# First attention of a transformer block on eight cores: heads one by one against query chunks with four heads side by side

## The chip, the cores and the metric

One Trainium2 chip with eight NeuronCores on two dies. Every core runs the same program: the first attention is computed whole on each of them, the second attention and the experts for the core's own 256 rows. The metric is the device time of the slowest core in microseconds. Engines are named as in the profile: PE (TensorE), PEld (its weight loads), DVE (VectorE), ACT (ScalarE), POOL (GpSimd) and SP (SyncE, whose queue issues the DMAs).

## The reference

x has shape (1, 2048, 256). The part that the change touches is the first attention with 16 heads of 16 columns, causal over 2048 tokens:

```python
qkv = (x @ w_qkv).reshape(B, T, 3, NH, HD)          # x normalised; D = 256, NH = 16, HD = 16
q, k = rotary_apply(q, cos, sin), rotary_apply(k, cos, sin)
scores = einsum('bhqd,bhkd->bhqk', q, k) / sqrt(HD)
attn = softmax(where(causal, scores, -inf))
out = einsum('bhqk,bhkd->bhqd', attn, v) @ w_o
x = x + layernorm(out)
```

Then follow a second attention (16 heads, 4 key/value heads of 128), a router and eight experts, each with its norms and residuals. They are not touched.

## The kernel before, in words

Products that need full precision are made from two fp32r halves, a high and a low one (`three_products`). A head's score product has 64 rows for that (q high and low against k high and low) and two more rows for the negated row maximum against ones, so that the exponential needs no bias.

`stage_front` goes through four chunks of 512 tokens: layer norm, transposes, projection to q, k and v, rotation (`rotate` on DVE, `add` on POOL), the split in high and low part, and stores to the DRAM tensor `qk_a`; values stay in SBUF as `V_all`. POOL clears the stacks meanwhile.

`stage_attention_a` then takes the 16 heads one after another. Each head's q and k come back from `qk_a` to one of three stacks Qst and Kst of 128 rows by 2048 columns (`load`, L689 and L690). Two passes run side by side, one head apart:

- the bounds: 40 score pieces a head of queries by keys (`piece`, L765) go to a ring of three PSUM banks, and DVE takes each row's maximum (L889, and L886 with the addition of `bar_later` on the diagonal). The maxima are turned on PE, split in two and written by DMA into the head's Q stack (L698, L700).
- the softmax: 10 slots a head, each of four key tiles by 512 queries (`scores`, L799, keys by queries), exponentials on ACT in instructions of two banks (L857), on the diagonal a bound and a multiplication with 0 or 1 on POOL (L737, L739), and the product with the values (`values`, L819), whose four key tiles go to four groups of 32 columns of PE; DVE adds the groups after a turn (L779, L916).

The order on PE comes from `attention_a_plan`: in each slot the two halves of the scores, the values of two slots before and four or five ring steps between them. Every engine works through its instructions in the order written; semaphores tie them.

With the last head, `OutputRows` starts on chunk 0 of the output: normalise (POOL), turn, project with w_o, and two layer norms. `stage_middle` goes on with chunks 1 to 3 and projects keys and values of the second attention.

## Time and profile before

| | us |
|---|---|
| median of 2 runs | 1073.81 (1072.90 to 1074.73) |
| the profiled execution | 1074.8 |
| its span, slowest core | 1073.0 |
| PE busy | 932.8 |
| DVE busy | 742.4 |
| ACT busy | 585.4 |
| POOL busy | 414.1 |

The span is 1.8 us shorter than the time of the same execution. Spans of the eight cores lie between 1067.6 and 1073.0 us. Busy time of PE is modelled: matmuls overlap, so the pitch from start to start in the timeline tells more than the mean of one.

### The profile page before, as it was taken

Reading aid. Unit: us, or ns where it says so; the run is one execution under the profiler, and the core shown is the slowest. Engines: PE = TensorE matmul, PEld = TensorE weight load, DVE = VectorE, ACT = ScalarE, POOL = GpSimd, SP = SyncE. Lnnn points to the kernel's source line nnn. Section 1 sums busy time; section 2 is a strip of 40 time slices with the busy share of each in tenths; the row PEclk is TensorE's granted clock in tenths of the full one; section 3 lists DMA queues with packets and bytes.
Section 4 is the critical chain, followed back from the end, with each engine's and each line's share of the span. In section 5 each row is a group of like instructions: output and inputs, shape, how many; then the busy total and the mean of one; then the engine's idle time right before and its main releaser. Section 6 shows DMA issues by size and latency. Waiting matters only on the chain. (4 is left out here: it accounts for less than half of the span.)

```text
span 1073.0 us, 16689 instructions; the slowest of 8 cores (1067.6 to 1073.0 us)
## 1 busy us (share of the span) xinstructions
PE 932.8 (87%) x5836; PEld 664.5 (62%) x5836; DVE 742.4 (69%) x1843; ACT 585.4 (55%) x951; POOL 414.1 (39%) x408
## 2 busy tenths in 40 slices
PE   4924499999999999999998866796999999679997
PEld 3812265555555555565554455684777777579997
DVE  4844588888878888888884377667555565366775
ACT  3520066666666666666667634584544443456664
POOL 5840035545444445554543435592200000034442
PEclk9965599999999999999999969898999999789999
DMA  5651101100000001100001034114100000264410
GB/s 167 181 187 53 52 1 40 40 35 34 34 35 36 35 40 41 40 38 36 33 17 50 2 93 114 53 26 138 46 2 1 1 1 1 97 212 188 171 55 11
DMA packets 17731, 65.38 MB, mean 61 GB/s; under 512 B 3056, under 2 KB 4464, under 8 KB 14576
## 3 DMA queue, kind: packets, MB, share of 16 engines
q1 hardware_dynamic: 17648, 64.31, 18.3%
q8 instruction: 47, 0.77, 0.3%
q14 instruction: 36, 0.29, 0.1%
HBM read 54.86 MB, written 8.65 MB: 59 GB/s over the span
## 5 line engine op out<-in xcount | busy, mean ns | idle before, releaser
L857 ACT ACTIVATE p_a<-ps_aa 128x1024 f32<-128x1024 f32 x320 | 284.4, 938 | 202.3 <-PE ps_aa L799 200.0
L889 DVE TENSOR_REDUCE mxp_a<-ring_aa 128x1 f32<-128x512 f32 x384 | 249.8, 685 | 40.1 <-PE ring_aa L765 38.5
L765 PE MATMUL ring_aa<-Kst,Qst 128*128 128x512 f32 (+2 forms) x640 | 235.2, 420 | 35.9 <-DMA Kst<-qk_a 35.5
L765 PEld LDWEIGHTS ring_aa<-Kst,Qst 128*128 128x128 f32 x640 | 123.6, 196 | 170.4 <-DVE mxp_a L889 81.7
L737 POOL TENSOR_SCALAR p_a<-p_a 128x256 f32<-128x256 f32 x128 | 108.3, 846 | 297.0 <-ACT p_a L857 297.0
L799 PE MATMUL ps_aa<-Qst,Kst 128*128 128x512 f32 (+1 forms) x640 | 192.4, 383 | 13.7 <-DMA Qst<-nmT_lo_a 13.3
L886 DVE CUSTOM_DVE_ANT_0 ring_aa<-ring_aa,bar_later 128x128 f32<-128x128 f32 (+3 forms) x256 | 125.4, 500 | 61.5 <-PE ring_aa L765 57.2
L819 PE MATMUL po_aa<-p_a,Vh 128*32 128x512 f32 (+3 forms) x1408 | 155.8, 506 | 3.5 <-POOL p_a L739 2.8
L799 PEld LDWEIGHTS ps_aa<-Qst,Kst 128*128 128x128 f32 x640 | 110.9, 190 | 33.1 <-DMA Qst<-nmT_lo_a 13.6
L739 POOL TENSOR_TENSOR p_a<-p_a,keep_causal 128x256 f32<-128x256 f32 x128 | 94.1, 735 | 10.7
L1453 PEld LDWEIGHTS b_po<-V_b,b_pT 128*128 128x128 f32 x576 | 73.3, 191 | 34.8 <-issue 33.4
L1649 POOL TENSOR_TENSOR e_w_lo<-spare,e_w_hi 128x768 fp32r<-128x768 f32 x10 | 19.4, 1942 | 169.9 <-ACT e_w_hi L1720 169.9
L1418 PE MATMUL b_ps<-K_b,O_then_Q 128*128 128x512 f32 (+1 forms) x160 | 76.1, 561 | 8.1 <-PEq L1033 8.1
L1453 PE MATMUL b_po<-V_b,b_pT 128*128 128x128 f32 x576 | 78.2, 276 | 3.9 <-DVE b_o L1574 3.8
L1547 DVE TENSOR_REDUCE b_mx<-b_ps 128x1 f32<-128x512 f32 (+1 forms) x80 | 50.9, 636 | 42.3 <-PE b_ps L1418 25.8
L819 PEld LDWEIGHTS po_aa<-p_a,Vh 128*32 128x32 f32 x1408 | 39.3, 108 | 48.8 <-issue 29.4
L98 PE MATMUL e_ph<-e_hT_hi,e_w_lo 128*128 128x256 f32 x224 | 63.8, 285 | 0.0
L97 PE MATMUL e_ph<-e_hT_hi,e_w_hi 128*128 128x256 f32 x224 | 63.7, 284 | 0.0
L99 PE MATMUL e_ph<-e_hT_lo,e_w_hi 128*128 128x256 f32 x224 | 63.4, 283 | 0.0
L1508 ACT ACTIVATE b_pT<-b_pt 128x512 f32<-128x512 f32 (+1 forms) x40 | 23.0, 574 | 72.7 <-PE b_pt L1442 72.7
L1501 ACT ACTIVATE b_p<-b_ps,b_bias 128x512 f32<-128x512 f32 (+1 forms) x80 | 50.9, 643 | 17.0 <-DVE b_bias L1555 16.8
L1649 POOL TENSOR_TENSOR e_w_lo<-e_w,e_w_hi 128x768 fp32r<-128x768 f32 x18 | 33.6, 1869 | 47.3 <-ACT e_w_hi L1720 47.3
(228 smaller groups left out, 1716.7 us busy)
## 6 DMA issues: line engine op xcount, KB each, us to landing
e_w<-in_w_experts SPq DMA_DIRECT2D x5, 2688.0 KB, 11.0
Qst<-qk_a SPq DMA_DIRECT2D x32, 256.0 KB
Kst<-qk_a SPq DMA_DIRECT2D x32, 256.0 KB
spare<-in_w_experts SPq DMA_DIRECT2D x3, 2688.0 KB, 11.6
qk_a<-fr_r_hi SPq DMA_DIRECT2D x16, 256.0 KB, 4.3
qk_a<-fr_r_lo SPq DMA_DIRECT2D x16, 256.0 KB, 4.1
O_then_Q<-in_x SPq DMA_DIRECT2D x4, 512.0 KB, 10.5
spare<-in_x SPq DMA_DIRECT2D x4, 512.0 KB, 6.4
```

Of the source, the lines that this page charges most:

```text
L97: nc.tensor.matmul(out, w_hi, x_hi, start=first, stop=False, skip_group_check=True)
L98: nc.tensor.matmul(out, w_lo, x_hi, start=False, stop=False, skip_group_check=True)
L737: nc.gpsimd.tensor_scalar(e, e, LIMIT, None, ALU.min).then_inc(bounded, 1)
L739: nc.gpsimd.tensor_tensor(e, e, core.keep_causal[:], ALU.mult).then_inc(masked, 1)
L765: nc.tensor.matmul(bank[:, 0:wide], Q[b][:, i * P:(i + 1) * P], K[b][:, c * CH:c * CH + wide], start=True, stop=True, skip_group_check=Tru ...
L799: last = nc.tensor.matmul(ps[:, half, j, c0:CH], K[b][:, kt * P:(kt + 1) * P], Q[b][:, i * CH + c0:(i + 1) * CH], start=True, stop=True, s ...
L819: last = nc.tensor.matmul(po[group * VW:(group + 1) * VW, c0:c1], V[t % NB][:, TPC * q + g, :], p[:, (2 * s + g // 2) % NPP, g % 2, c0:c1] ...
L857: nc.scalar.activation(p[:, pair % NPP, :, c0:CH], ps[:, half, :, c0:CH], ACT.Exp, scale=SCALE_A).then_inc(exped, 1)
L886: nc.vector.tensor_tensor_reduce(bank[:, 0:w], bank[:, 0:w], core.bar_later[:, CH - w:], 1.0, -LIMIT, ALU.add, ALU.max, accum_out=mxp[:, i ...
L889: nc.vector.tensor_reduce(mxp[:, i, c:c + 1], bank[:, 0:w], axis=AX.X, op=ALU.max).then_inc(ring_free, 1)
L1418: last = nc.tensor.matmul(out, Q[:, g, j, :, :].rearrange("p h r -> p (h r)"), K[:, g, k0 * P:(k0 + size) * P], start=True, stop=not ends_ ...
L1453: last = nc.tensor.matmul(po[:], pT[:, k % NPT, i * P:(i + 1) * P], V[:, k0 + i, g * HDB:(g + 1) * HDB], start=k0 + i == 0, stop=ends_unit ...
```

## The change

The front and the first attention become one stage, and the order is turned: chunks of 512 queries outside, and in a chunk four groups of four heads. Chunk i needs only the keys of chunks 0 to i, so attention starts when chunk 0 is projected. The projections of the next chunk (`front_steps`) stand between the attention steps of this one. `attention_a_steps` writes the order down for all engines with numbers for the time that reductions and exponentials take.

- A head takes 48 rows (three products instead of four) and two for the maximum, so two heads lie on the two 64-row halves of the partitions. A piece is a pair of matmuls, one on each half, to two banks, and one DVE reduction over both. The ring has two slots of two banks.
- A unit of the softmax is one key tile of four heads: two pairs of score matmuls, four exponentials of one bank each, and four value matmuls, each head with its own 32-column group, 17 columns wide. Scores have three banks.
- The causal mask is added by a bf16 matmul of 128 columns after each score matmul on the diagonal (`mask_q`, `mask_k` against the identity). DVE's addition and POOL's two operations go.
- DVE divides by the sum itself and writes the output. The output rows of chunk 0 move to the start of `stage_middle`, with the loads of x and w_o.

```diff
...
+GH = 4
+NG = HA // GH
+GROUPS = [(i, g) for i in range(NC) for g in range(NG)]
+NGR = len(GROUPS)
+HR = P // 2
+TERMS = 3 * HDA
+ROWS = TERMS + 2
+NSTACK = HA // 2
+VA = HDA + 1
+VW = 32
+NQR = 4
+NSB = 3
+NPU = 3
+LAG = 2
+UNITS_A = [(n, kt) for n, (i, g) in enumerate(GROUPS) for kt in range(TPC * (i + 1))]
+FIRST_UNIT = [sum(TPC * (i + 1) for i, g in GROUPS[:n]) for n in range(NGR + 1)]
+KINDS = (1, 0)
+RING_STEPS = ("piece", "maxima", "outputs", "rows", "rotate", "project")
...
+def front_steps(c):
+
+
+    q, k = 0, 1
+    return [[("ones", c), ("norm", c)],
+            [("rows", c, 0)], [("rows", c, 1)],
+            [("rotate", c, k, 0)], [("rotate", c, k, 1), ("sum", c, k)],
+            [("rotate", c, q, 0), ("split", c, k)], [("rotate", c, q, 1), ("sum", c, q)],
+            [("project", c, 0)], [("project", c, 1), ("split", c, q), ("tables", c + 1)] if c + 1 < NC else
+            [("project", c, 1), ("split", c, q)],
+            [("keys", c * NG + g) for g in range(NG)]]
...
+    uses = []
+    for i in range(NC):
+        side = front_steps(i + 1) if i + 1 < NC else []
+        gap = 2 * (i + 1)
+        k = 0
+        for g in range(NG):
+            n = i * NG + g
+            pieces = [("piece", n, st, t, c) for st in range(2) for t in range(TPC) for c in range(i + 1)]
+            for m, piece in enumerate(pieces):
+                uses.append([piece] + ([("bound", n)] if m == len(pieces) - 1 else []))
+                if m == min(2, len(pieces) - 1) and n:
+                    uses.append([("maxima", n - 1)])
+                k += 1
+                if side and k % gap == 0:
+                    uses.append(side.pop(0))
+        uses += side
+    uses.append([("maxima", NGR - 1)])
...
+    def scores():
+
+        nonlocal unit, half, exponents
+        n, kt = UNITS_A[unit]
+        j = max(0, kt - TPC * GROUPS[n][0])
+        steps.append(("scores", unit, half))
+        exponents += 2 * ((CH - j * P) + 112) * 0.8
+        while todo:
+            steps.append(todo.pop(0))
+        if half:
+            if unit >= LAG:
+                values(unit - LAG)
+            unit, half = unit + 1, 0
+            if unit == FIRST_UNIT[n + 1] and n + NQR < NGR:
+                owed.append(n + NQR)
+                ask()
+        else:
+            half = 1
+
+    def values(u):
+        steps.append(("values", u))
+        n = UNITS_A[u][0]
+        if u + 1 == FIRST_UNIT[n + 1]:
+            todo.extend([("copy", n), ("outputs", n)])
+
+    def due(by):
+
+        if unit == len(UNITS_A):
+            return False
+        n = UNITS_A[unit][0]
+        return n in ready and ready[n] <= by and exponents <= by
...
+            if step[0] == "piece":
+                _, n, st, t, c = step
+                reduced += 2 * piece_width(GROUPS[n][0], t, c) + 150
+            elif step[0] in RING_STEPS:
+                reduced += 1100
+            if step[0] == "maxima":
+                ready[step[1]] = reduced + 4500
+        if unit < len(UNITS_A) and ready.get(UNITS_A[unit][0], reduced + 1) > reduced:
+            exponents = max(exponents, reduced)
+        while due(reduced):
+            scores()
...
+        K = sb("K_a", [P, NSTACK, T], F32R)
+        Q = sb("Q_a", [P, NQR, 2, CH], F32R)
+        p = sb("p_a", [P, NPU, GH, CH])
...
+        ring = psum("ring_aa", [P, 2, 2, CH])
+        ps = psum("ps_aa", [P, NSB, CH])
+        po = psum("po_aa", [P, CH])
...
+                def keys(n):
+                    i, g = GROUPS[n]
+                    sp.wait_ge(ones_set, 2 * (i + 1))
+                    sp.wait_ge(stored, 64 * (spread(i, 1) + 1))
+                    for hh in range(2):
+                        src = parts(1, g, hh, i)
+                        dst = K[hh * HR:hh * HR + TERMS, 2 * g:2 * g + 2, i * CH:(i + 1) * CH]
+                        sp.dma_start(raw(dst[0:HDA]), src[0:HDA]).then_inc(qk_loaded[n % NQR], 16)
+                        sp.dma_start(raw(dst[HDA:TERMS]), src).then_inc(qk_loaded[n % NQR], 16)
+
+                def queries(n):
+                    i, g = GROUPS[n]
+                    wait(sp, scored, GH * FIRST_UNIT[n - NQR + 1] if n >= NQR else 0)
+                    sp.wait_ge(stored, 64 * (spread(i, 0) + 1))
+                    for hh in range(2):
+                        src = parts(0, g, hh, i)
+                        dst = Q[hh * HR:hh * HR + TERMS, n % NQR, :, :]
+                        sp.dma_start(raw(dst[0:2 * HDA]), src).then_inc(qk_loaded[n % NQR], 16)
+                        sp.dma_start(raw(dst[2 * HDA:TERMS]), src[0:HDA]).then_inc(qk_loaded[n % NQR], 16)
+
+                def maxima(n):
+                    def rows(part):
+                        for hh in range(2):
+                            at_row = hh * HR + TERMS + part
+                            src = (nmT_hi, nmT_lo)[part][8 * hh:8 * hh + 8, n % 2, :]
+                            sp.dma_start(raw(Q[at_row:at_row + 1, n % NQR, :, :]), raw(src)).then_inc(max_loaded[n % 2], 16)
+
+                    sp.wait_ge(max_hi, n + 1)
+                    rows(0)
+                    wait_freed(sp, ("maxima", n))
+                    rows(1)
...
+                def piece(n, st, t, c):
+
+                    i, g = GROUPS[n]
+                    if (st, t, c) == (0, 0, 0):
+                        pe.wait_ge(qk_loaded[n % NQR], (n // NQR + 1) * 128)
+                        if n == 0:
+                            pe.wait_ge(const_loaded, 16 * len(consts))
+                    banks = take(("piece", n, st, t, c))
+                    w = piece_width(i, t, c)
+                    wide = max(w, 2 * P)
+                    for hh in range(2):
+                        s = slice(hh * HR, hh * HR + TERMS)
+                        last = nc.tensor.matmul(banks[:, hh, 0:wide], Q[s, n % NQR, st, t * P:(t + 1) * P],
+                                                K[s, 2 * g + st, c * CH:c * CH + wide], start=True, stop=c < i, skip_group_check=True)
+                    if c == i:
+                        for hh in range(2):
+                            last = nc.tensor.matmul(banks[:, hh, t * P:(t + 1) * P], core.identb[:], mask_q[:], start=False, stop=True,
+                                                    skip_group_check=True)
+                    last.then_inc(ring_filled, 1)
...
+                def scores(u, st):
+
+                    n, i, g, kt, diagonal, c0 = unit_of(u)
+                    if kt == 0 and st == 0:
+                        pe.wait_ge(max_loaded[n % 2], (n // 2 + 1) * 64)
+                    b = GH * u + 2 * st
+                    s0 = min(c0, 2 * P)
+
+                    wait(pe, exped, b + 2 - NSB)
+                    for hh in range(2):
+                        s = slice(hh * HR, hh * HR + ROWS)
+                        last = nc.tensor.matmul(ps[:, (b + hh) % NSB, s0:CH], K[s, 2 * g + st, kt * P:(kt + 1) * P],
+                                                Q[s, n % NQR, st, s0:CH], start=True, stop=not diagonal, skip_group_check=True)
+                        if not diagonal:
+                            last.then_inc(scored, 1)
+                    if diagonal:
+                        for hh in range(2):
+                            nc.tensor.matmul(ps[:, (b + hh) % NSB, c0:c0 + P], core.identb[:], mask_k[:], start=False, stop=True,
+                                             skip_group_check=True).then_inc(scored, 1)
...
+                    pe.wait_ge(exped, GH * (u + 1))
+                    for h in range(GH):
+                        last = nc.tensor.matmul(po[h * VW:h * VW + VA, c0:CH], V[:, kt, GH * g + h, :], p[:, u % NPU, h, c0:CH],
+                                                start=kt == 0, stop=u + 1 == FIRST_UNIT[n + 1], skip_group_check=True)
+                    last.then_inc(valued, 1)
...
+                def scores(u, st):
+                    n, i, g, kt, _, c0 = unit_of(u)
+                    wait(act, valued, u - NPU + 1)
+                    for hh in range(2):
+                        b = GH * u + 2 * st + hh
+                        act.wait_ge(scored, b + 1)
+                        nc.scalar.activation(p[:, u % NPU, 2 * st + hh, c0:CH], ps[:, b % NSB, c0:CH], ACT.Exp,
+                                             scale=SCALE_A).then_inc(exped, 1)
...
+                    nc.vector.tensor_reduce(mx[:, n % 2, col:4 * GH:2 * GH, c], pair(step)[:, :, 0:piece_width(i, t, c)], axis=AX.X,
+                                            op=ALU.max).then_inc(free(step), 1)
...
-                            pool.wait_ge(exped, pair + 1)
-                            nc.gpsimd.tensor_scalar(e, e, LIMIT, None, ALU.min).then_inc(bounded, 1)
-                            pool.wait_ge(bounded, n)
-                            nc.gpsimd.tensor_tensor(e, e, core.keep_causal[:], ALU.mult).then_inc(masked, 1)
...
-                                nc.vector.tensor_tensor_reduce(bank[:, 0:w], bank[:, 0:w], core.bar_later[:, CH - w:], 1.0, -LIMIT,
-                                                               ALU.add, ALU.max, accum_out=mxp[:, i, c:c + 1]).then_inc(ring_free, 1)
...
+                out_rows.load_x(sp, 0)
+                out_rows.load_x(sp, 1)
...
+                turn_o(0)
+                out_rows.project(pe, 0, py)
                 turn_o(1)
...
+                out_rows.low_weights(dve)
+                out_rows.low_part(dve, 0, tr)
+                steps = out_rows.first_steps(dve, py)
...
+
+            V_a = core.spare[:, 0:NT * HA * VA].rearrange("p (t h d) -> p t h d", t=NT, h=HA)
+            stage_attention_a(core, x, wa, cos_a, sin_a, ident, consts, masks, O_all, V_a, O_all, qk_a)
```

PE inside the body before, between the diagonal slots of two heads (L765 is a piece, L799 scores, L819 values):

```order
L799 MATMUL ps_aa<-Qst,Kst 128x512 x2
L765 MATMUL ring_aa<-Kst,Qst 128x512
L765 MATMUL ring_aa<-Kst,Qst 128x256
L799 MATMUL ps_aa<-Qst,Kst 128x512 x2
L765 MATMUL ring_aa<-Kst,Qst 128x512
L819 MATMUL po_aa<-p_a,Vh 32x512 x4
```

The same place in the change (L509 is a piece, L513 its mask, L540 scores, L562 values of four heads):

```order
L509 MATMUL ring_aa<-K_a,Q_a 128x512 x2
L540 MATMUL ps_aa<-Q_a,K_a 128x512 x2
L509 MATMUL ring_aa<-K_a,Q_a 128x512 x2
L513 MATMUL ring_aa<-mask_q,identb 128x128 x2
L540 MATMUL ps_aa<-Q_a,K_a 128x512 x2
L562 MATMUL po_aa<-p_a,spare 17x512 x4
```

Each `x2` of L509 and L540 is a pair on the two halves. On the diagonal of chunk 0, with a mask behind every pair and parts of chunk 1's front in between:

```order
L540 MATMUL ps_aa<-Q_a,K_a 128x384 x2
L546 MATMUL ps_aa<-mask_k,identb 128x128 x2
L509 MATMUL ring_aa<-K_a,Q_a 128x256 x2
L513 MATMUL ring_aa<-mask_q,identb 128x128 x2
L540 MATMUL ps_aa<-Q_a,K_a 128x256 x2
L546 MATMUL ps_aa<-mask_k,identb 128x128 x2
```

Over the whole new stage 814 neighbours in PE's order change between 64-row halves, full array and 32-column groups; before, 316 changed between full array and column groups in front and attention together.

The SP queue at the start of the attention stage before:

```order
L689 DMA Qst<-qk_a 32x1x2048
L690 DMA Kst<-qk_a 32x1x2048
```

and this pair five more times before the first maxima; in the change, after the stores of chunk 0, it is

```order
L367 DMA qk_a<-fr_r_hi 16x8x512 x2
L367 DMA qk_a<-fr_r_lo 16x8x512 x2
L358 DMA fr_cos<-in_cos_a 128x512
L359 DMA fr_sin<-in_sin_a 128x512
L381 DMA K_a<-qk_a 16x2x512
L382 DMA K_a<-qk_a 32x2x512
```

with L381 and L382 eight times each and then L391 and L392 (queries) eight times each. The source of a Qst or Kst load has an outer size of 2, that of the new loads 16 or 32.

## Rows read from the trace of the kernel before

**Rows 1.** Page, part 2: forty slices of the span, busy tenths.
```profile
PE   4924499999999999999998866796999999679997
DVE  4844588888878888888884377667555565366775
PEclk9965599999999999999999969898999999789999
```

**Rows 2.** Busy time by stretch; columns: us, PE, PEld, DVE, ACT, POOL, clock, DMA share, GB/s.
```profile
80.00:90.00 10.00, 0.00 (x0) 0.00 (x0) 0.00 (x0) 0.00 (x0) 0.00 (x0) 0.50 0.13 54
100.00:125.00 25.00, 20.16 (x38) 10.13 (x37) 21.05 (x56) 0.00 (x0) 0.00 (x0) 0.50 0.13 53
131.00:612.00 481.00, 471.04 (x2929) 276.08 (x2929) 381.04 (x995) 318.73 (x386) 229.71 (x281) 0.99 0.09 33
618.00:728.00 110.00, 83.02 (x413) 70.22 (x414) 76.20 (x175) 59.28 (x110) 64.91 (x44) 0.87 0.27 70
1000.00:1025.00 25.00, 25.00 (x218) 24.99 (x217) 17.42 (x33) 17.04 (x37) 11.24 (x7) 1.00 0.57 221
```

**Rows 3.** Timeline (start us, us, engine, line), front and start of the attention stage.
```profile
22.62 0.69 DVE L237 TENSOR_TENSOR fr_turn<-fr_pq,fr_cos 128x512 f32<-128x512 f32 x1 [3.21 <-PE fr_pq L99]
...
72.82 0.60 SPq L689 DMA_DIRECT2D Qst<-qk_a  x1
75.38 6.17 SPq L689 DMA_DIRECT2D Qst<-qk_a  x1
...
93.90 2.63 PE L765 MATMUL ring_aa<-Kst,Qst 128*128 128x256 f32 x6 [33.30 <-DMA Kst<-qk_a]
...
133.98 1.22 PE L799 MATMUL ps_aa<-Qst,Kst 128*128 128x512 f32 x2 [13.30 <-DMA Qst<-nmT_lo_a]
```

**Rows 4.** Timeline, start of the middle stage.
```profile
618.60 0.33 SPq L495 DMA_DIRECT2D V_b<-in_woa  x1
...
624.86 0.55 PE L97 MATMUL md_py<-or_wo_hi,or_oT_hi 128*128 128x256 f32 x1 [4.13 <-DVE rstd L584]
```

**Rows 5.** Timeline of PE inside the attention body.
```profile
302.25 0.63 PE L765 MATMUL ring_aa<-Kst,Qst 128*128 128x512 f32 x2
302.72 0.62 PE L799 MATMUL ps_aa<-Qst,Kst 128*128 128x512 f32 x2
```

**Rows 6.** Timeline of PE, value blocks near the body's end.
```profile
584.10 1.06 PE L819 MATMUL po_aa<-p_a,Vh 128*32 128x512 f32 x8
585.09 1.18 PE L799 MATMUL ps_aa<-Qst,Kst 128*128 128x512 f32 x4
...
610.64 1.92 PE L819 MATMUL po_aa<-p_a,Vh 128*32 128x512 f32 x16
```

**Rows 7.** Timeline, turns and first output rows at the body's end.
```profile
588.43 0.63 PE L779 MATMUL ring_aa<-ident,oT_a 128*128 128x128 f32 x4 [0.31 <-ACT oT_a L867]
...
598.79 1.09 PE L517 MATMUL ring_aa<-ident,spare 128*128 128x128 f32 x8
...
604.33 0.39 PE L97 MATMUL ring_aa<-or_wo_hi,or_oT_hi 128*128 128x256 f32 x1
...
614.15 1.66 DVE L596 SCALAR_TENSOR_TENSOR spare<-ring_aa,rstd,spare 128x256 f32<-128x256 f32 x4
```

**Rows 8.** Groups by line and shape, 0 to 625 us: busy, mean ns, idle before.
```profile
L857 ACT ACTIVATE p_a<-ps_aa 128x1024 f32<-128x1024 f32 x256 | 252.8, 1024 | 201.9 <-PE ps_aa L799 200.0
L889 DVE TENSOR_REDUCE mxp_a<-ring_aa 128x1 f32<-128x512 f32 x384 | 249.8, 685 | 40.1 <-PE ring_aa L765 38.5
L857 ACT ACTIVATE p_a<-ps_aa 128x512 f32<-128x512 f32 x64 | 37.8, 590 | 0.4
L270 POOL TENSOR_TENSOR fr_r<-fr_turn 128x512 f32<-128x512 f32 x16 | 22.3, 1408 | 13.4 <-DVE fr_turn L237 13.2
L916 DVE TENSOR_REDUCE O_then_Q<-ring_aa 128x68 f32<-128x272 f32 x48 | 21.1, 439 | 22.2 <-PE ring_aa L779 22.2
L237 DVE TENSOR_TENSOR fr_turn<-fr_pq,fr_cos 128x512 f32<-128x512 f32 x16 | 10.9, 681 | 5.6 <-PE fr_pq L99 4.0 <-issue 0.8 <-DMA fr_sin<-in_sin_a 0.8
```

891 lines of the change are left out of this document (340 added, 551 removed).

## The prediction

> **What bounds the kernel now.** I read the forty slices first. Between slices 6 and 22 PE shows 9 at full clock and DVE 8; slices 3 to 5 are nearly empty, at half clock [rows 1]. The table by stretches puts numbers to it: from 131 to 612 us PE is busy 471.0 of 481.0 us at clock 0.99, DVE 381.0, ACT 318.7, POOL 229.7; from 80 to 90 us no engine works, while the core's DMA moves 54 GB/s at a share of 0.13 [rows 2]. The SP queue's timeline says what that is: loads of Qst and Kst for the first heads, of which the first six take the queue 0.6 us each to issue and the seventh 6.17, with the first score piece at 93.90 and the first masked-softmax scores at 133.98 [rows 3]. So there are three costs before the middle stage starts at 618.60 [rows 4]: a front of some 70 us, 60 us of loading and first bounds, and 481 us in which PE sets the pace, one slot (four key tiles of one head's 512 queries) each 481/160 = 3.0 us. The profiled execution took 1074.8 us (span 1073.0), the median of the runs is 1073.81; the sum is made against 1074.8.
>
> **Prices of PE.** Two 512-column pieces take PE from 302.25 to the next scores at 302.72, 0.47 us, so one is 0.235 us [rows 5]. A block of four value matmuls in 32-column groups starts at 584.10 and the next scores follow at 585.09: 0.99 us; two such blocks in a row end 0.86 us later than one (1.92 against 1.06), so 0.13 us of each block is the change into and out of the column groups, 0.065 a change [rows 6]. Eight 128-column transposes take 1.09 us, four 0.63: 0.115 each [rows 7].
>
> **Check of the recipe on before.** From 131 us on, some 905 matmuls of 512 columns at 0.235, 296 narrower ones at about 0.14, 96 full value blocks at 0.86 and 64 diagonal ones at 0.65, 316 mode changes and 272 transposes give 213 + 41 + 124 + 20 + 31 = 429 us, and out-projection work some 5 more. Measured: 481. The last tenth is waits that no group shows as idle.
>
> **Start.** The front of chunk 0 alone now precedes the first piece. Its projections start where they did, the first rotation at 22.62 [rows 3]. Then k and q go in turn through one buffer: k rotated by 24 us, two POOL sums (up to 1.4 each, [rows 8]) to 26.6, q's four rotations at 0.68 with k's low part between them to 30.5, q's sums to 33, its split when k's stores have landed, near 35, 2 us, and the last stores issued at 38 to 39, an estimate from these durations. Then 16 key loads and 4 query loads are issued at 0.6 us each [rows 3], 12 us, and the last needs 2 to 4 us: first piece near 54 us instead of 93.90. These loads have 16 or 32 rows as outer size where Qst's and Kst's had 2, and the share of 0.13 is two of sixteen engines. If they too ran at 54 GB/s, 1.9 MB would take 35 us, and the first piece would come at 77: my upper end; the lower is 50. By the Trainium skill (DMA: Bandwidth & Descriptors, Why a DMA increments its semaphore by 16 and not by 1) a DMA uses the largest number of engines up to 16 that divides the outer sizes of both sides; that gives 16 for the new loads, and 54 stands.
>
> **The attention body.** A unit is now one key tile of four heads: 160 units as before, each with 2 piece pairs, 2 score pairs, one value block.
> - Off the diagonal (96 units). PE: four pairs and a value block. No row shows matmuls on 64-row halves. Lower bound of a pair: two weight loads, and where weights limit, 218 fit in 25 us, so 2 x 0.115 = 0.23 [rows 2]. Upper bound: one after the other, 0.47. I take 0.235, nearest to what the 32-column groups do, which share their time fully [rows 6]. PE 4 x 0.235 + 0.99 = 1.93 us. DVE: two reductions of 2 x 512; 512 cost 0.685 and 272 cost 0.439 [rows 8], 1.025 ns an element, so 1.21 each: 2.42 us. ACT: four exponentials of 512; one is 0.590, of 1024 1.024 [rows 8], that is less than 2.4. DVE bounds: 96 x 2.42 = 232 us.
> - On the diagonal (64 units). PE has 4 pairs 0.94, eight bf16 mask matmuls of 128 columns at 0.115 = 0.92 (bounds 0.055, a quarter of a 512-column one, and 0.14), about ten mode changes 0.65, value block 0.54 on average of its four widths: 3.05 us. DVE only 1.6. PE bounds: 64 x 3.05 = 195 us.
> - Output turns 16 x 4 x 0.115 and maxima 16 x 0.3: 12 us (256 turns before) [rows 7]. The fronts of chunks 1 to 3, now between steps: 72 matmuls of 512 columns and 72 of 256, 24 turns: 28 us on PE. On DVE the 24 rotations at 0.681 [rows 8] fall where PE bounds.
> Sum 232 + 195 + 12 + 28 = **467 us**. The straight PE sum is 419 us (640 pairs 150, 512 masks 59, 814 changes 53, value blocks 117, turns, maxima and fronts 40) and DVE's 379 (192 reductions at 1.21, 128 on the diagonal at 0.82 on average, 42 for the rest). Perfect mixing of the two kinds of unit would reach 419; no mixing, with a tenth of waits as before, 509. 467 is also 419 with those waits (457) and a little.
>
> **What goes at no gain.** POOL's bound-and-multiply on 256 exponential blocks goes with the mask; POOL was busy 229.7 of 481 us [rows 2] and nobody's last wait but at a few diagonal value blocks. DVE's addition on the diagonal goes too, into the price of PE's masks.
>
> **End.** After the last piece 19 units remain, with exponentials as their bound, some 0.7 us a unit above the share counted: 10 us (5 to 15). The output rows of chunk 0 (turn, project, normalise) ran inside the old stage: projection at 604.33, its add at 614.15 [rows 7]. They now stand at the head of the middle stage, where the first projection came 6.3 us after its start [rows 4] and the clock is low. x and the weights are loaded only now. Keys and values of chunk 0 wait for the whole chain: projection 3 to 5.5 us, then some 12 us of DVE and ACT steps in a row. I take 15 us (10 to 20). The rest of the program is unchanged.
>
> **Sum.** 54 + 467 + 10 = 531 us at the start of the middle stage against 618.6: 87.6 us less; 15 given back; 1074.8 - 72.6 = **1002 us**. With the ends of every term the other way: 50 + 419 + 5 + 10 gives 940, 58 + 509 + 15 + 20 gives 1058.
>
> **Rivals.**
> 1. Better fed: PE's straight sum holds, body 419: 954 us. For it: off the diagonal PE has 0.49 us a unit to spare, which pieces and masks of the next group can use. Against: the ring has two slots, the score banks are three, and PE takes all in one order, so that a value block of 0.99 us stands between a freed slot and its next pair. 0.12.
> 2. Mode changes and coupling: 814 changes against 316. A lone turn is busy 0.275 us where its pitch is 0.115; were this tail of 0.16 paid at every change, the 814 - 2 x 96 = 622 of them outside the off-diagonal units cost 59 us more: 1061; with a tenth of waits on the body 1103. For it: pieces, mask, scores, mask, values alternate on the diagonal. Against: the 0.13 for two changes in [rows 6]. 0.12. The Trainium skill (TensorEngine Tiling, Key Properties) says that changing the tiling mode, not just the tile, drains TensorE. By that rule each of the 498 added changes would pay a drain.
> 3. The other side: pairs on the halves do not overlap. Place: every piece and score pair. Price 0.235 more each, off the diagonal PE 2.87 over DVE's 2.42 (96 x 0.45 = 43), on it 64 x 0.94 = 60: body 570, total 1105 and up to 1156 with waits. It decides from a pair of 0.40 us on, where the 72.6 us are spent. For it: no row shows halves at work, and weights come one after the other. Against: the column groups overlap fully. 0.08. The Trainium skill (TensorE: Matmul & The Clock Gate, Part 3) says that matmuls on different row groups run concurrently, starts some 4 ns apart; by it a pair is 0.22 us.
> 4. Clock. From 100 to 125 us the clock stayed at half (1.2 GHz) with PE busy 20.16 of 25 us, paced by DVE [rows 2]. Off the diagonal DVE will pace PE again, now at 1.93 of 2.42 us. Held at half for the whole body, pairs and values double: PE about 3.65 and 5.1 us a unit, 758 us in all, 1293. Against: at half clock PE would be busy without pause, and with PE so the clock was full in slices 6 to 22 [rows 1]. 0.05, and a quarter of the body so would give about 1075.
>
> Forecast case, 965 to 1052: 0.63. **Chances** by the 2% that a measurement of this kernel can tell (1052 and 1095): faster 0.77, within 0.11, slower 0.12. Range 940 to 1075: it takes rival 1, the forecast and the lower part of rival 2, and leaves out the rest of 2, 3 and 4, some 0.2.
>
> **What would show it.** First piece on the halves at 50 to 58 us; the two matmuls of a pair starting within 0.05 us and pairs 0.235 to 0.3 apart; DVE's two-bank reduction 1.2 us at 192 pieces; value blocks still 0.9 to 1.0 us; DVE near 95% busy late in the body, PE near 100% early; clock 1.0 throughout; middle stage starting near 531 and 15 us longer. It is wrong if pairs start 0.2 us or more apart, if the clock shows 0.5 in the body, or if the stretch after the first piece takes over 540 us.

## The result and the profile after

The changed kernel takes 1318.94 us in the median (1308.83 to 1358.03, 11 runs) against 1075.09 for the kernel before, measured beside it: ratio 1.225 (1.222 to 1.228). The prediction was 1002 us, range 940 to 1075, with a chance of 0.77 for faster. Sign and range both missed. In some executions of a kernel a part of the cores has a lower granted clock than the rest and takes some per cent longer; ratios and the times of the experiments leave these executions out unless they are said to be over all executions.

The page of the kernel after, part 2, in forty slices of 32.7 us (of before: [rows 1]):

```profile
PE   4287878888888888878888878757869999968997
DVE  3343453445555444565666520076676556536776
PEclk9575567558778557785978785578989999978999
```

The clock row is what to see. Before it holds 9 from slice 6 to 22; now it swings between 5 and 9 for the whole first attention, up to slice 26, and only then settles. DVE, which was to bound the body at 9, shows 3 to 6, and 2 to 0 in its last three slices. PE shows 7 or 8.

Busy time by stretch, core 5 (columns: us, PE, PEld, DVE, ACT, POOL, clock, DMA share, GB/s; x counts instructions, and the x of ACT over four is about the number of units done). First 60 to 840 us, which is the body, then single stretches:

```profile
60.00:840.00 780.00, 647.82 (x3307) 248.16 (x3308) 369.30 (x427) 328.32 (x675) 47.50 (x30) 0.69 0.11 23
...
425.00:450.00 25.00, 21.70 (x98) 7.32 (x90) 11.62 (x12) 11.88 (x23) 0.69 (x1) 0.50 0.64 118
450.00:475.00 25.00, 23.52 (x102) 6.81 (x94) 9.11 (x9) 9.82 (x21) 0.00 (x0) 0.50 0.00 1
...
550.00:575.00 25.00, 21.51 (x148) 7.37 (x144) 15.77 (x15) 16.17 (x33) 0.00 (x0) 0.98 0.00 1
...
625.00:650.00 25.00, 20.29 (x141) 6.98 (x141) 14.70 (x15) 14.34 (x32) 0.00 (x0) 1.00 0.00 1
```

PE is as busy at clock 0.50 as at 1.00 (21.70 and 23.52 of 25 us against 21.51 and 20.29), but does two thirds of the work: 44 exponentials in the two slow stretches, 65 in the two fast ones.

The timeline of the start (start us, us, engine, line), to be held against [rows 3], and the start of the middle stage, against [rows 4]:

```profile
37.98 0.41 SPq L381 DMA_DIRECT2D K_a<-qk_a  x1
...
52.87 0.43 SPq L392 DMA_DIRECT2D Q_a<-qk_a  x1
...
55.01 0.58 PE L509 MATMUL ring_aa<-K_a,Q_a 48*128 48x256 f32 x2 [22.58 <-DMA Q_a<-qk_a]
...
838.54 0.36 SPq L753 DMA_DIRECT2D V_b<-in_woa  x1
```

The first piece comes at 55.01 instead of 93.90. The middle stage starts at 838.54 instead of 618.60, 220 us late. From there to the end of the span it takes 1307.3 - 838.5 = 468.8 us, before 1073.0 - 618.6 = 454.4. So all that the forecast missed lies between 55 and 838 us.

One unit at full clock, with what its engines wait for (L509 piece, L540 scores, L562 values, L616 exponentials, L679 the bound's reduction):

```profile
630.00 0.50 PE L509 MATMUL ring_aa<-K_a,Q_a 48*128 48x512 f32 x2
630.34 0.40 PE L540 MATMUL ps_aa<-Q_a,K_a 50*128 50x512 f32 x2
630.54 2.36 DVE L679 TENSOR_REDUCE mx_a<-ring_aa 128x2 f32<-128x1024 f32 x2 [1.50 <-PE ring_aa L509]
630.57 0.39 PE L509 MATMUL ring_aa<-K_a,Q_a 48*128 48x512 f32 x2
630.83 1.09 ACT L616 ACTIVATE p_a<-ps_aa 128x512 f32<-128x512 f32 x2 [0.56 <-PE ps_aa L540]
631.48 0.49 PE L540 MATMUL ps_aa<-Q_a,K_a 50*128 50x512 f32 x2 [0.52 <-ACT p_a L616]
631.90 1.05 PE L562 MATMUL po_aa<-p_a,spare 128*17 128x512 f32 x8
...
632.88 0.44 PE L509 MATMUL ring_aa<-K_a,Q_a 48*128 48x384 f32 x2
```

- Scores at 630.34, the next pair at 630.57: a pair on the two halves costs 0.23 us inside a run of pairs, 0.34 as the first one behind a value block (630.00 to 630.34), 0.42 as the last one ahead of one (631.48 to 631.90). Halves do run side by side.
- The value block takes 631.90 to 632.88, 0.98 us, as before.
- The second score pair waits 0.52 us for ACT. With three score banks it needs the first exponential of the pair before to be through: that one's scores start at 630.34, ACT begins at 630.83, and PE goes on at 631.48, 1.14 us from pair to pair.
- DVE waits 1.50 us ahead of its two reductions. It doesn't bound.

From 630.00 to 632.88 the unit takes 2.88 us, where 1.93 of PE under 2.42 of DVE had been counted. The same piece of program at half clock:

```profile
453.94 1.91 PE L562 MATMUL po_aa<-p_a,spare 128*17 128x512 f32 x8
455.77 0.79 PE L509 MATMUL ring_aa<-K_a,Q_a 48*128 48x512 f32 x2
456.37 0.63 PE L540 MATMUL ps_aa<-Q_a,K_a 50*128 50x512 f32 x2
456.80 0.52 PE L509 MATMUL ring_aa<-K_a,Q_a 48*128 48x384 f32 x2
457.25 0.40 PE L513 MATMUL ring_aa<-mask_q,identb 128*128 128x128 bf16 x2
457.74 0.79 PE L540 MATMUL ps_aa<-Q_a,K_a 50*128 50x512 f32 x2
458.46 1.91 PE L562 MATMUL po_aa<-p_a,spare 128*17 128x512 f32 x8
```

Value block 1.83, pairs 0.43 to 0.72, no wait in these rows: 4.5 us from block to block. PE does not stop here (it is busy 23.52 of the 25 us from 450 to 475), and the clock stays at half.

**The books of the body.** PE busy times granted clock is about PE's time at full clock: 647.8 x 0.69 = 447 us, an estimate, since busy time is modelled. So the clock costs 648 - 447 = 201 us, PE stands idle for 780 - 648 = 132 us, and its work is 447 where the straight sum said 419. Predicted were 467, that is 419 and 48 of waits. Against that 28 (work) + 84 (waits) + 201 (clock) = 313 us; measured is 838.5 - 531 = 307.5. These are the slowest core's rows; on the eight cores the clock of this stretch lies between 0.69 and 0.73.

### The profile page after: what moved, and what is told of

Its sections match the earlier page's. It is cut to its first block and busy times, and to the rows that moved or that the text cites. A ratio compares the mean times of both kernels' runs of the same rounds, so it can differ in the third digit from the quotient of the medians.

```text
span 1307.3 us, 16238 instructions; the slowest of 8 cores (1273.7 to 1307.3 us)
## 1 busy us (share of the span) xinstructions
PE 1064.5 (81%) x6028; PEld 605.3 (46%) x6028; DVE 680.5 (52%) x1170; ACT 573.7 (44%) x1200; POOL 198.9 (15%) x125
## 5 line engine op out<-in xcount | busy, mean ns | idle before, releaser
L616 ACT ACTIVATE p_a<-ps_aa 128x512 f32<-128x512 f32 (+3 forms) x640 | 306.6, 531 | 399.9 <-PE ps_aa L540 255.6
L679 DVE TENSOR_REDUCE mx_a<-ring_aa 128x2 f32<-128x1024 f32 (+2 forms) x320 | 332.4, 1063 | 278.0 <-PE ring_aa L509 141.8
L540 PE MATMUL ps_aa<-Q_a,K_a 50*128 50x512 f32 (+2 forms) x640 | 182.2, 566 | 68.5 <-ACT p_a L616 63.8
L509 PE MATMUL ring_aa<-K_a,Q_a 48*128 48x512 f32 (+2 forms) x640 | 187.1, 586 | 55.7 <-DVE mx_a L679 25.6
L562 PE MATMUL po_aa<-p_a,spare 128*17 128x512 f32 (+3 forms) x1280 | 199.1, 706 | 0.0
L509 PEld LDWEIGHTS ring_aa<-K_a,Q_a 48*128 48x128 f32 x640 | 77.8, 240 | 217.6 <-issue 132.6
L540 PEld LDWEIGHTS ps_aa<-Q_a,K_a 50*128 50x128 f32 x640 | 77.5, 239 | 171.2 <-ACT p_a L616 148.6
L449 POOL TENSOR_TENSOR fr_r<-fr_turn 128x512 f32<-128x512 f32 x8 | 10.2, 1274 | 279.3 <-DVE fr_turn L668 249.0
L1374 PE MATMUL b_pt<-ident,b_p 128*128 128x128 f32 x288 | 44.7, 273 | 2.5 <-DVE R_own L1516 1.7
L513 PE MATMUL ring_aa<-mask_q,identb 128*128 128x128 bf16 x256 | 45.3, 272 | 0.0
```

Of the source, the lines that this page charges most:

```text
L509: last = nc.tensor.matmul(banks[:, hh, 0:wide], Q[s, n % NQR, st, t * P:(t + 1) * P], K[s, 2 * g + st, c * CH:c * CH + wide], start=True, ...
L540: last = nc.tensor.matmul(ps[:, (b + hh) % NSB, s0:CH], K[s, 2 * g + st, kt * P:(kt + 1) * P], Q[s, n % NQR, st, s0:CH], start=True, stop= ...
L562: last = nc.tensor.matmul(po[h * VW:h * VW + VA, c0:CH], V[:, kt, GH * g + h, :], p[:, u % NPU, h, c0:CH], start=kt == 0, stop=u + 1 == FI ...
L616: nc.scalar.activation(p[:, u % NPU, 2 * st + hh, c0:CH], ps[:, b % NSB, c0:CH], ACT.Exp, scale=SCALE_A).then_inc(exped, 1)
L679: nc.vector.tensor_reduce(mx[:, n % 2, col:4 * GH:2 * GH, c], pair(step)[:, :, 0:piece_width(i, t, c)], axis=AX.X, op=ALU.max).then_inc(fr ...
```

## The experiments

Theories at the outset: **A**, matmuls on 64-row halves hold the clock low; **B**, the pauses in which PE waits for ACT and DVE do; **C**, the masks and their mode changes cost the time. Ratios are to the kernel before beside the experiment on the same chip, with an interval where there is one. That kernel took 1095.82 to 1099.25 us beside e1 to e4, 1072.38 beside e5 to e8, 1098.47 and 1111.32 beside e9 to e12 and 1070.60 beside e13 to e15. It varies more than several of the effects, so ratios of different groups are not held against each other; the variants of the changed kernel are compared with its own 1318.94 us (1308.83 to 1321.87 in the executions that count here), by the start of the middle stage (838.5) and by the clock of the body. e1, e4, e5, e6, e10 and e15 rest on one execution each, the others with a ratio on two or three.

The clocks in the expectations are means over the whole span, where the changed kernel's cores have 0.76 to 0.81; clocks "of the body" are those of the rows shown, where it has 0.69 to 0.73.

### e1: full rows

Q has a copy for each half with zeros in the other half's rows; every score matmul and every piece takes all 128 rows. (Some buffers lie elsewhere and POOL clears Q first.)

```diff
-                        s = slice(hh * HR, hh * HR + TERMS)
-                        last = nc.tensor.matmul(banks[:, hh, 0:wide], Q[s, n % NQR, st, t * P:(t + 1) * P],
-                                                K[s, 2 * g + st, c * CH:c * CH + wide], ...)
+                        last = nc.tensor.matmul(banks[:, hh, 0:wide], Q[:, n % NQR, hh, st, t * P:(t + 1) * P],
+                                                K[:, 2 * g + st, c * CH:c * CH + wide], ...)
```

> Every head's queries get a tile of their own with the other half of the rows zero, so that each score matmul uses all 128 rows; same pieces, units, masks and order, no other change but where some buffers lie. The matmuls of a pair can then not share their time. Theory A (the matmuls on 64-row halves are what keeps TensorE at its lower clock): the clock returns to 0.95 or more in the attention body, a unit off the diagonal costs TensorE 4 x 0.235 + 0.98 = 2.87 more than before but at full clock, and the whole takes 1100 to 1160 us although TensorE has more work. Theory B (waits for ACT and DVE between the steps keep it low, the halves do not matter): the clock stays near 0.7 and the time rises above 1400 us. Theory C (masks and mode changes on the diagonal): clock rises only off the diagonal, since score and mask now share one mode; about 1250 us.

Measured: 1223.04 us, ratio 1.11; mean clock 0.94 to 0.95 on every core. Its body:

```profile
60.00:750.00 690.00, 576.86 (x3300) 289.17 (x3299) 367.33 (x425) 327.11 (x674) 47.92 (x30) 0.97 0.12 26
```

The count of instructions, the waits (113 us idle) and the engines beside PE are nearly those of after, but the clock is 0.97 instead of 0.69 (0.95 to 0.98 on the eight cores). PE's work is 577 x 0.97 = 560 us, 113 more than with halves; 640 pairs at 0.235 more each would be 150. Even so it is 7% faster than after (1223.04 against 1318.94). This speaks for A on the clock and against B. But the time missed its expectation of 1100 to 1160: with the clock nearly full the kernel is still 11% slower than before, in part by those 113 us, so the clock is not the whole cause.

### e2: every pair twice

```diff
-                    for hh in range(2):
+                    for hh in (0, 1, 0, 1):
```

(the same for scores)

> The changed kernel with every pair of score matmuls and of pieces issued twice, the same products written over themselves: as much more TensorE time as in e1, but still on halves. Theory A: halves do not lift the clock however many there are; at the lower clock a unit takes 1.8 us more, time 1450 to 1600 us. Theory B, in the form that TensorE only lacks work between its waits: the clock rises to 0.95 and the time falls to 1100 to 1200 us. Theory C: as A, less where masks are.

Measured: ratio 1.256 (1.248 to 1.263), 1377.03 us; body clock 0.79, PE busy 732.91 of 845 us. Twice as many pairs on the halves raise the clock from 0.69 to 0.79 and cost 4% (1377.03 against 1318.94). None of the three expectations had this. So the halves don't hold the clock down by being there; with more of them it comes up in part. A in its plain form is too simple.

### e3: no masks

The causal mask is left out of the computation, in pieces and in scores.

```diff
-                    if c == i:
-                        for hh in range(2):
-                            last = nc.tensor.matmul(banks[:, hh, t * P:(t + 1) * P], core.identb[:], mask_q[:], start=False, stop=True, ...)
```

> The changed kernel without the 512 mask matmuls and so without the mode changes around them; scores on the diagonal are left unmasked. Theory A: the clock stays low; the body loses 64 x 1.5 to 2 us, time 1180 to 1230 us. Theory B: as A. Theory C: the clock returns to above 0.9 and the time falls to 950 to 1000 us.

Measured: 1238.21 us (1231.97 and 1244.44), ratio 1.129, just above the 1180 to 1230 of theory A; the middle stage starts at 763.3, 75 us earlier than in after. PE busy 550.54 of 703 us at clock 0.70: the work falls from 447 to 385 us, the clock stays. C is wrong on the clock. The 512 masks cost 62 us at full clock, 0.12 each with their mode changes, where 0.115 and a part of the 53 us for changes were counted.

### e4: half the bound

The reductions off the diagonal read half of their columns.

```diff
-...pair(step)[:, :, 0:piece_width(i, t, c)], axis=AX.X,
+...pair(step)[:, :, 0:piece_width(i, t, c) // (2 if c < i else 1)], axis=AX.X,
```

> The changed kernel with DVE reducing only the first half of each piece off the diagonal (0.68 instead of 1.21 us; the row bound leaves the other half out). Theory A: clock unchanged, time falls by less than 4%, 1270 to 1319 us, since DVE is busy only half of the body. Theory B: DVE's share of the waits goes, the clock rises by 0.1 or more and the time falls below 1200 us. Theory C: no change.

Measured: 1271.18 us, ratio 1.158; middle start at 800.9 instead of 838.5. Its body:

```profile
60.00:801.00 741.00, 617.18 (x3301) 236.73 (x3301) 271.10 (x427) 328.05 (x675) 47.54 (x30) 0.73 0.11 24
```

DVE gives back 98 us of its work and the stage 38. Of these only 8 are PE's idle time (741 - 617 = 124 us, before 132); the rest comes with the clock, 0.73 instead of 0.69, and 0.73 is also what the best core of after has. So DVE is not the bound, and that PE waits less for it is shown for 8 us only.

### e5: DVE and ACT nearly without work

```diff
-...pair(step)[:, :, 0:piece_width(i, t, c)], axis=AX.X,
+...pair(step)[:, :, 0:64], axis=AX.X,
-nc.scalar.activation(p[..., c0:CH], ps[:, b % NSB, c0:CH], ACT.Exp, scale=SCALE_A)...
+ce = c0 + 64 if i else CH
+nc.scalar.activation(p[..., c0:ce], ps[:, b % NSB, c0:ce], ACT.Exp, scale=0.0)...
```

> Left out of the computation: every bound reduction on DVE takes 64 columns of each bank, and the exponentials of chunks 1 to 3 take 64 columns and give 1; PE's instructions are the same. DVE and ACT then have next to nothing to do, and PE waits for neither. Theory A (the clock stays low because score matmuls use the 64-row halves): the clock stays near 0.8, PE is busy without pause, the body shrinks only by the waits, to about 1150 to 1230. Theory B (the pauses in which PE waits for ACT and DVE keep the clock low): the clock goes to 0.95 or more and the time below 1020.

Measured: 1199.24 us, ratio 1.118; the middle stage starts at 731.3.

```profile
60.00:731.00 671.00, 599.19 (x3284) 227.34 (x3282) 130.69 (x421) 142.84 (x673) 47.59 (x30) 0.74 0.11 26
...
400.00:450.00 50.00, 45.17 (x257) 16.15 (x257) 9.63 (x34) 9.54 (x55) 0.00 (x0) 0.78 0.04 9
...
600.00:650.00 50.00, 45.04 (x259) 15.77 (x251) 9.58 (x33) 9.94 (x57) 0.00 (x0) 0.80 0.01 1
```

DVE and ACT work 10 of 50 us each, PE 45 of 50, and the clock is still 0.78 to 0.80 there and 0.74 over the body. B does not explain the clock. But the waits have a part in it: the clock of the body is 0.74 to 0.82 on the eight cores, after's 0.69 to 0.73. And their share of the time is real: over 60 to 731 us PE's idle time is 72 us instead of 132, and the stage is 107 us shorter.

### e6, e9, e10: more of the array at once

e6 lets each half take all of its 64 rows (zeros against ones in the added ones; POOL clears Q first). e10 makes the value matmuls 32 columns wide instead of 17. e9 does both.

```diff
-                        s = slice(hh * HR, hh * HR + TERMS)
+                        s = slice(hh * HR, (hh + 1) * HR)
```
```diff
-po[h * VW:h * VW + VA, c0:CH], V[:, kt, GH * g + h, :], ...
+po[h * VW:(h + 1) * VW, c0:CH], Vw[:, kt, (GH * g + h) * VA:(GH * g + h) * VA + VW], ...
```

> Each half now takes all of its 64 rows (the 14 to 16 further rows are zeros against ones), so a pair covers the whole array in two tiles; the piece's bound carries an old maximum along, the softmax is unchanged. If the clock hangs on how many rows are in use at once (theory A in its first form), it rises towards 0.95 and the time falls below 1250. If it hangs on the tiles themselves, or on waits (B), clock 0.78 to 0.80 and 1300 to 1340.

> Padded halves as in e6, and each head's value matmul takes 32 columns of the values instead of 17 (the further 15 belong to the next head; their outputs are not used), so pairs cover 128 rows and value blocks 128 columns. Same number of matmuls, none longer at the same clock. Theory A (the clock hangs on how much of the array is in use): clock from 0.83 towards 0.95 and the time from 1266 to 1030 to 1150; below 1052 it would beat the kernel before. Rival (only score rows count, or the tiles as such): clock 0.83, 1250 to 1280.

> The 32 columns alone, the halves left at 48 and 50 rows. Theory A: clock from 0.79 to between 0.82 and 0.90, 1180 to 1270. Rival: no change, 1300 to 1340.

Measured: e6 1265.81 us, ratio 1.180, clock of the body 0.77 (middle start 795.0). e9 1253.43 and 1260.65 us, ratio 1.138, clock 0.79 (781.9). e10 1340.05 us, ratio 1.213, clock 0.65 (871.1). The body of e6:

```profile
60.00:795.00 735.00, 593.14 (x3300) 231.37 (x3300) 368.16 (x427) 328.21 (x675) 47.57 (x30) 0.77 0.10 24
```

The same 3300 matmuls on 64 rows instead of 48 or 50 take 43 us less, all of it clock: PE is busy 55 us less and idle 10 more, and the work is 593 x 0.77 = 457 us, about as in after. On the eight cores the clock of the body is 0.77 to 0.80, after's 0.69 to 0.73. The 14 to 16 rows hold zeros on one side and add nothing to a sum; that they are fed is enough. Wider values show no gain: e10 lies above every execution of after and its clock is not higher, and e9 is 0.4 to 1% from e6. e6 came out between its two expectations (mean clock 0.83 to 0.85), e9 and e10 came out as their rivals said, and the 1030 to 1150 us of theory A for e9 was wrong.

### e7: both heads on one half

```diff
-                        s = slice(hh * HR, hh * HR + TERMS)
+                        s = slice(0, TERMS)
```

(The same for the scores with ROWS. The upper head repeats the lower one's scores.)

> Both matmuls of a pair lie on the lower half, so they run one after the other, 0.23 us more a pair at full clock (the upper head repeats the lower one's scores). PE is then busy about as long as with full rows (e1_full_rows, clock 0.94), but on half of the rows. Theory A (only rows of the whole array count): clock 0.5 to 0.8 and over 1350. If what counts is how much of the time PE streams, whatever the rows: clock 0.93 or more and about 1240, as e1.

Measured: 1596.85 and 1611.36 us, ratio 1.50, mean clock 0.635 to 0.662 over the span.

```profile
60.00:1124.00 1064.00, 993.38 (x3307) 448.67 (x3306) 376.72 (x427) 328.40 (x675) 47.48 (x30) 0.52 0.07 17
...
800.00:850.00 50.00, 48.40 (x158) 20.37 (x156) 16.59 (x15) 16.97 (x36) 0.00 (x0) 0.50 0.00 0
```

The matmuls run one after the other as in e1, PE is busy 48.40 of 50 us, and the clock is 0.50 there and 0.52 over the body. e1 differs in the rows that each of these matmuls takes (and in the cleared Q), and has 0.97. This is the clearest pair of the study, and it makes A's second form: in this order of work the clock goes with how many rows of the array the score matmuls occupy, not with how much of the time PE is busy. The next experiment shows that it is no plain rule.

### e8, e14: the kernel before on fewer rows

```diff
-nc.tensor.matmul(bank[:, 0:wide], Q[b][:, i * P:(i + 1) * P], K[b][:, c * CH:c * CH + wide], ...)
+nc.tensor.matmul(bank[:, 0:wide], Q[b][0:64, i * P:(i + 1) * P], K[b][0:64, c * CH:c * CH + wide], ...)
```

(scores alike; e14 has 0:66, which is all that holds data)

> The kernel before with its pieces and scores on rows 0 to 63 alone (the two rows of the maximum are left out, so the softmax is not a shifted one). Nothing else moves: same count, same waits, no pairs. Theory A: the clock of the body falls from 0.99 to between 0.5 and 0.8 and the time rises by 150 us or more. Theory B, or one in which only pairs side by side matter: 1075 to 1105, no change against the kernel before.

> The kernel before, with its pieces and scores on rows 0 to 65 alone: rows 66 to 127 hold only zeros or multiply zeros, so the result is the same. e8 took rows 0 to 63 and fell to clock 0.50 with PE never idle. If the clock hangs on the size of the row tile (64 or 128), clock 0.93 and ratio 1.00 here. If it hangs on the count of rows fed, it falls about as in e8: body clock 0.5 for a good part, ratio 1.1 to 1.25.

Measured, e8: 1322.40 us (1220.78 to 1405.18) against 1096.33, medians over all executions, as none of e8 is even over its cores; ratio 1.21. In the profiled run the cores took from 1102.8 to 1291.5 us. Core 0, then core 1 of this run:

```profile
300.00:400.00 100.00, 100.00 (x338) 53.64 (x334) 47.98 (x119) 38.44 (x44) 25.33 (x31) 0.50 0.05 20
...
300.00:400.00 100.00, 99.95 (x605) 56.69 (x598) 82.26 (x212) 64.06 (x78) 48.84 (x61) 1.00 0.09 37
```

On core 0 PE is busy 100.00 of 100 us and the clock at half, and so it is from 200 to 600 us. On core 1 it is 0.69 from 100 to 200 us and 1.00 in each 100 us after that up to 600, with the same instructions on the same 64 rows. What differs from core to core is when the clock rises: on core 6 within 140 to 160 us, on cores 1, 4 and 5 within 160 to 180, on cores 7 and 3 after 200 and 220, on core 2 after 500 and on core 0 near 600. In the kernel before all eight cores have 0.99 or 1.00 from 140 us on. So here 64 rows delay the rise of the clock, but in these rows it does not come down again once it is full. In the four runs of e8 no core is under 1102 us, while in the three runs of the kernel before beside it none is over 1099, and its even cores take 1064 to 1071.

e14: 1124.57 us (1121.17 to 1127.68) against 1110.10, again over all executions, ratio 1.013. Its best cores take 1070 to 1075 us in three runs and 1096 in the fourth. The clock from 140 to 160 us in the kernel before (core 7, its lowest) and in e14 on core 2, and from 180 to 240 us on core 4:

```profile
140.00:160.00 20.00, 19.87 (x119) 11.63 (x118) 17.45 (x47) 13.80 (x16) 6.25 (x8) 0.99 0.00 1
...
140.00:160.00 20.00, 20.00 (x87) 12.61 (x86) 13.99 (x35) 9.76 (x13) 5.60 (x8) 0.67 0.00 1
...
180.00:240.00 60.00, 60.00 (x209) 32.94 (x201) 29.55 (x73) 22.77 (x26) 18.79 (x25) 0.50 0.06 23
```

From 131 to 612 us, core 2 and core 4 of e14:

```profile
131.00:612.00 481.00, 471.36 (x2890) 277.73 (x2891) 379.73 (x986) 315.06 (x382) 228.61 (x280) 0.98 0.09 33
...
131.00:612.00 481.00, 479.66 (x2630) 281.49 (x2631) 366.09 (x944) 285.77 (x343) 207.26 (x256) 0.87 0.08 30
```

66 rows do not fit on one half, so by the expectation a clock that hangs on the size of the row tile should be as before. It is not: from 140 to 160 us all eight cores have 0.50 to 0.74 where before has 0.99 or 1.00, cores 4 to 6 stay at half until some 255 us with PE busy without pause, and the middle stage starts between 621.0 and 669.9 us, before between 617.3 and 621.7. This is the late rise of e8 again, only shorter (there 652.4 to 841.4). So it speaks for the count of rows fed having a part, and against the size of the tile as the only thing that counts.

Some executions of the kernel before have slow cores too. What such cores show is on record in one trace, that of e13: cores 0 to 3, 6 and 7 are some 30 us slower there than 4 and 5, with a clock of 0.81 from 720 to 870 us where core 4 has 1.00; but in the first attention all eight have 1.00 from 120 us on. The late rise of e8 and e14 lies elsewhere and is another thing, as far as one trace tells.

### e11, e12: what is left when nobody is waited for

e11 is e9, e12 is e1, both with e5's cut of DVE and ACT.

> e9 with the bound reductions and the exponentials of chunks 1 to 3 cut to 64 columns (and these give 1), so PE waits for neither DVE nor ACT. Theory A: clock 0.97 or more and the bare sum of PE: 55 us, 419, the end part: 960 to 1000. If the remaining waits are what holds e9 back, this shows their price; if the clock stays at 0.87 as in e5 (1193), A in this form is wrong.

> e1 (full rows, one matmul after the other) with the same cut of DVE and ACT. Bare PE sum: 419 + 640 x 0.235 = 569 us of body at clock 1: 1080 to 1110. e1 took 1242 at clock 0.94, so by this the waits between the engines cost e1 130 to 160 us; if it comes out above 1200, PE's own sum is wrong.

Measured: e11 1135.27 us, ratio 1.028, middle start 662.1; e12 1154.89 us, ratio 1.045, middle start 669.1. Their bodies, e11 first:

```profile
60.00:662.00 602.00, 524.30 (x3296) 212.18 (x3294) 131.55 (x424) 143.31 (x674) 47.62 (x30) 0.88 0.13 29
```
```profile
60.00:669.00 609.00, 545.60 (x3284) 283.11 (x3282) 129.93 (x421) 153.68 (x673) 47.92 (x30) 0.98 0.13 29
```

Both expectations (960 to 1000, 1080 to 1110) were too low. e11's clock is 0.88 (0.87 to 0.91 on the eight cores), not 0.97; against e9's 0.79 (0.79 to 0.82), on the same rows, this shows again that the waits have a part in the clock. And both have waits: even with exponentials of 64 columns PE idles 78 and 63 us. Between e1 and e12, both at full clock, lie 750.9 - 669.1 = 82 us, which is what ACT and DVE cost the changed order at their full length. A unit of e11 at full clock:

```profile
311.06 0.50 PE L515 MATMUL ring_aa<-K_a,Q_a 64*128 64x512 f32 x2
311.39 0.40 PE L546 MATMUL ps_aa<-Q_a,K_a 64*128 64x512 f32 x2
312.16 0.50 PE L546 MATMUL ps_aa<-Q_a,K_a 64*128 64x512 f32 x2 [0.37 <-ACT p_a L623]
312.58 1.07 PE L568 MATMUL po_aa<-p_a,spare 128*32 128x512 f32 x8
313.58 0.51 PE L515 MATMUL ring_aa<-K_a,Q_a 64*128 64x512 f32 x2
```

The second score pair waits 0.37 us for an exponential of 64 columns: the way from PE through ACT and back costs that much even so. Neither of the two beats the kernel before, though DVE and ACT cost them next to nothing.

### e15: two score banks

e1 with `NSB = 2`.

> e1 (full rows, clock 0.94) with two score banks instead of three, so each pair of scores waits for both exponentials of the pair before instead of the first. This doubles the suspected coupling. If the score banks are what costs e1 its 80 us over e12 (750.9 against 669.1 us at the start of the middle stage), a wait of about one more exponential (0.59 us) for some 320 pairs shows: middle start at 850 to 940, 1340 to 1430 in all. If PE is late anyway, under 1280.

Measured: 1298.83 us, ratio 1.21 (e1 1.11); middle start 828.9, 78 us after e1's 750.9. From 60 us to there PE is idle for 769 - 604 = 165 us, in e1 for 113, and the clock is 0.93 instead of 0.97: 52 of the 78 us are waits and the rest goes with the clock. The bank matters as the mechanism says, but by 78 us over 320 pairs, 0.24 each, and not a whole exponential of 0.59. The expected 850 to 940 was too high.

### e13: the start alone, in the kernel before

```diff
-                        sp.dma_start(raw(Q[b][rows, :]), q[i:i + 1].broadcast_to([2, HDA, T]))...
-                        sp.dma_start(raw(K[b][rows, :]), k)...
+                        for j in range(2):
+                            half = slice((2 * i + j) * HDA, (2 * i + j + 1) * HDA)
+                            sp.dma_start(raw(Q[b][half, :]), q[i])...
+                            sp.dma_start(raw(K[b][half, :]), k[j])...
```

> The kernel before, with each load of a head's stacks (outer size 2) written as two loads of 16 rows each (outer size 16); everything else the same. This isolates the step of the prediction on the start. If the outer size sets how many of the sixteen engines take part, the six loads that now take 4.6 to 6.2 us each on the queue become twelve of some 0.6 us, the first score piece comes at 76 to 82 us instead of 93.9, the first scores at 103 to 115 instead of 134, the middle stage starts 15 to 27 us earlier, and the ratio to the kernel before is 0.975 to 0.987. Rival (the sixteen-engine share comes from something else, or the longer queue of 0.6 us issues delays the maxima of later heads): 0.995 to 1.01.

Measured: 1043.85, 1046.58 and 1046.76 us against 1070.60 for the kernel before, ratio 0.975 to 0.978; over all executions the medians are 1077.16 and 1110.10. In those three the cores take 1037 to 1045 us, in that one 1065 to 1069. SP queue and PE:

```profile
82.27 0.42 SPq L692 DMA_DIRECT2D Kst<-qk_a  x1
...
82.39 2.63 PE L767 MATMUL ring_aa<-Kst,Qst 128*128 128x256 f32 x6 [22.13 <-DMA Kst<-qk_a]
...
108.75 1.05 PE L801 MATMUL ps_aa<-Qst,Kst 128*128 128x512 f32 x2
```

The DMA share in this kernel (columns as above; of before: 0.13 and 54 GB/s in [rows 2]):

```profile
80.00:90.00 10.00, 7.25 (x16) 4.06 (x16) 6.79 (x22) 0.00 (x0) 0.00 (x0) 0.53 1.05 118
```

All 24 loads are issued by 82.7 us, 0.42 each; none takes the 6.17 us of [rows 3] (the three loads behind that one take 4.55 to 4.91). The first piece comes at 82.39 instead of 93.90, the first scores at 108.75 instead of 133.98, the middle stage at 590.5 instead of 618.6: 28 us, one more than the 15 to 27 expected. e13 is the version that beats both kernels.

## Why the prediction was wrong, point by point

- **Start, 54 us: the number right, 55.01, by two errors that cancel.** The loads with an outer size of 16 or 32 are issued 0.49 us apart instead of the 0.6 taken (twenty of them in 9.7 us, not 12), and none blocks the queue; but they take 6.3 to 6.8 us to land in the median, not 2 to 4. That the better spread brings the first piece forward was right, and e13 shows the same in the kernel before. By the Trainium skill (DMA: Bandwidth & Descriptors, Why a DMA increments its semaphore by 16 and not by 1) a load uses the largest number of engines up to 16 that divides the outer sizes of both of its sides, so two for an outer size of 2 and sixteen for 16. The trace agrees: from 80 to 90 us the DMA share is 0.13 before and 1.05 in e13.
- **Pairs, 0.235 us; value block 0.99; masks: right in size.** 0.23 inside a run of pairs and 0.98. Rival 3, pairs one after the other, did not happen. PE's work came to 447 us at full clock against 419. A part may be what the change of mode takes around a pair: 0.34 and 0.42 instead of 0.23, where 0.065 a change had been counted. But the recipe was as short on the kernel before: its 434 us stand against 471.04 x 0.99 = 466 there, 7% as well, and the prediction read that gap as waits although PE was busy 471.0 of 481.0 us.
- **"DVE bounds" off the diagonal, 2.42 us a unit: wrong.** 2.88 measured at full clock, with DVE waiting. The sum compared busy times of engines one by one. What decides in this unit is the way round: scores, first exponential, free bank, next scores, 1.14 us, with a value block in between on the same ordered engine. Rival 2 had named coupling, at 1061 to 1103 us. Waits were put at 48 us and are 132.
- **"Clock 1.0 throughout": the step that failed, 201 of the 307 us.** A clock of 0.5 in the body was among the prediction's own signs of being wrong. Rival 4 gave it 0.05, and its full price, 1293 us, is near the 1319 measured by luck: it took half clock for the whole body and no waits beside it, 758 us, where the body had 0.69 and 132 us of idle time, 780. It also put the low clock down to DVE's pace, and e5 takes that away and has 0.74. The argument against it was that at half clock PE would be busy without pause and that the clock follows. The first half is nearly true (453.94 to 458.46 has no pause, 450 to 475 us 1.5 of 25), the second is not: e7 and e8 show PE busy 48 of 50 and 100 of 100 us at clock 0.50. The kernel before had full-height matmuls only, so its trace showed nothing on halves, and I bounded their price in time but not in clock. The Trainium skill (TensorE: Matmul & The Clock Gate, Part 1) says that activity releases the throttle. On e8's core 0 the activity that the profile shows as busy did not, from 200 to 600 us.
- **Without the clock the kernel would probably still not have been faster.** This is an estimate, as no run has pairs on halves at full clock. Body work 447 at e1's clock of 0.97 and 132 us idle make 593 us, the middle stage at 653, some 1122 in all. e11, with next to no work for ACT and DVE, would by the same sum have 524 x 0.88 / 0.97 = 476 us of work, 78 idle and the middle stage at 614; from there it takes 470, some 1084 in all; the span of before is 1073.
- **After the last piece, 10 us more than the share counted: too low.** The last piece starts at 761.2, and the middle stage follows 77 us later. From 776 to 838 us only scores, values and exponentials are left, the clock is 0.50, PE is busy 50.76 of 62 us and a unit takes 4.1 us.
- **Middle stage and rest, 15 us given back: right.** 468.8 - 454.4 = 14.4. Which of the steps named in the prediction make it up is not shown.

It stays open what exactly the clock answers to. Shown are, for the body: 50 rows on one half 0.52 (e7), 50 and 48 rows on both 0.69, 64 on both 0.77, the pairs doubled 0.79, full height 0.97 (e1); that wider value matmuls don't raise it (e10); that less waiting does, 0.74 in e5 and 0.88 in e11; and that in the old order the same 64 rows run at 1.00 once the clock has risen, and at 0.50 until then (e8). A single rule for all of them I can't give.
